# Byte-quantised first x tiles, unheld first loads and a new order of work in a fused cross-attention and feed-forward kernel

### What does this kernel compute?

```python
h = layernorm(x)
x = x + matmul(fake_quant(h, s1, z1), fake_quant(ctx, s2, z2))
h = layernorm(x)
logits = einsum('bsd,ed->bse', h, gate_w)               # 8 experts
weights, selected = top_k(logits, 2); weights = softmax(weights)
result = einsum('bsd,od->bso', h, base_w) + base_b
low = einsum('bsd,erd->ebsr', h, lora_A)                # rank 16
lora_out = einsum('ebsr,eor,bse->bso', low, lora_B, w_full)
x = x + result + 2.0 * lora_out
```

### What does the change do?

The first four x tiles are quantised straight into the low bytes of a float16 tile that holds 1024.0 everywhere; a float16 between 1024 and 1279 has the integer above 1024 in its low byte, so the tile then reads 1024 + q, and the eviction after the transpose takes off 1024 + 128. The separate cut of these tiles goes. The constant 1/scale is folded into the logarithm's scale and bias, so that the steps to a tile's factor and offset are four instead of six (five for tile 0). The products of the scales are computed by GpSimd instead of VectorE. The holds in the load queue are removed, and context tiles 0 and 1 are issued ahead of x tile 1. `low_and_gate` becomes one call for each of its eight steps; those of tiles 2 to 4, and a few others, stand singly between other products (tile 2 at the end of the diff), and the order of work is new on all engines. The diff, cut to its core (the rest is order):

```diff
+BYTE_ONE = 1024.0
...
+        def low_bytes(t):
+
+            return c1[:, t, :].bitcast(U8).rearrange("p (d two) -> p d two", two=2)[:, :, 0]
...
             def load_x(t):
                 if t >= TPB:
                     context_scaled(sp, t - TPB)
-                if t == 0:
-                    for h in range(2):
-                        cols = slice(h * HALF, (h + 1) * HALF)
-                        sp.dma_start(x_sb[:, 0, cols], x_d[0][:, cols]).then_inc(x_in[0] if h == 0 else x0_rest, 16)
-                    return
                 if t == TPB:
                     for i in range(2, TPB):
                         sp.wait_ge(zfix_added[i], 16)
-                if t == 2:
-                    sp.wait_ge(x0_rest, 16)
                 sp.dma_start(x_sb[:, t, :], x_d[t]).then_inc(x_in[t], 16)
 
+            def load_first(h):
+                cols = slice(h * HALF, (h + 1) * HALF)
+                sp.dma_start(x_sb[:, 0, cols], x_d[0][:, cols]).then_inc(x_in[0] if h == 0 else x0_rest, 16)
+
             def load_context(k):
-                if k == 0:
-
-                    sp.wait_ge(consts, 4 + E)
-                elif k == 1:
-
-                    sp.wait_ge(x0_rest, 16)
                 if k < TPB:
...
-            load_x(0)
+            load_first(0)
+            load_first(1)
+            load_context(0)
+            load_context(1)
             load_x(1)
-            for k in range(0, 4):
+            load_context(2)
+            load_context(3)
+            load_x(2)
+            for k in range(4, 7):
                 load_context(k)
-            for k in range(2, 4):
-                load_x(k)
-                load_context(k + 2)
-            for k in range(6, 9):
-                load_context(k)
-            load_w(0)
+            load_x(3)
+            load_context(7)
+            load_b()
+            load_ag()
+            for k in range(0, 5):
+                load_w(k)
+            load_context(8)
+            for k in range(5, 8):
+                load_w(k)
             load_context(9)
-            load_w(1)
-            load_ag()
-            load_w(2)
-            load_w(3)
+            load_x(4)
             load_context(10)
-            load_x(4)
-            for k in range(4, 8):
-                load_w(k)
-            load_b()
             load_context(11)
             load_x(5)
-            for k in range(12, 16):
-                load_context(k)
-            store(0, 0)
+            load_context(12)
             load_x(6)
             load_x(7)
+            load_context(13)
+            load_context(14)
             transpose_c1(4)
...
+            def square_constants():
+
+                pool.wait_ge(q_loaded, 16)
+                chain(pool.tensor_scalar(q_sq[:, 0:1], q_in[:, 0:1], q_in[:, 0:1], 1.0, ALU.mult, ALU.mult))
+                pool.tensor_scalar(q_sq[:, 1:2], q_sq[:, 0:1], EPS, 1.0, ALU.mult, ALU.mult).then_inc(pool_step, 1)
+                steps[0] += 1
+                chain(pool.tensor_scalar(q_sq[:, 2:3], q_sq[:, 0:1], -0.5, 1.0, ALU.mult, ALU.mult))
+                pool.tensor_scalar(ss, q_in[:, 0:1], q_in[:, 2:3], 1.0, ALU.mult, ALU.mult).then_inc(sq_ready, 1)
+
+            def quant_constants():
+                pool.wait_ge(q_ready, 1)
+                pool.wait_ge(sq_ready, 1)
+                chain(pool.tensor_scalar(ssd1, ss, q_d[:, 1:2], 1.0, ALU.mult, ALU.mult))
+                chain(pool.tensor_scalar(ssd2, ss, q_d[:, 3:4], 1.0, ALU.mult, ALU.mult))
+                pool.tensor_scalar(ssdd, ssd1, q_d[:, 3:4], float(S2), ALU.mult, ALU.mult).then_inc(ss_ready, 1)
...
+            square_constants()
             scale_context(2)
             scale_context(5)
+            quant_constants()
...
                 act.wait_ge(var_ready[ln], t + 1)
-                act.activation(ln_v[:, ln, t:t + 1], mv[:, ln, t, 1:2], ACT.Ln,
-                               bias=eps[:, :]).then_inc(logv_ready[ln], 1)
+                if ln == 0:
+
+                    if t == 0:
+                        act.wait_ge(sq_ready, 1)
+                    act.activation(ln_v[:, ln, t:t + 1], mv[:, ln, t, 1:2], ACT.Ln,
+                                   bias=q_sq[:, 1:2], scale=q_sq[:, 0:1]).then_inc(logv_ready[ln], 1)
+                else:
+                    act.activation(ln_v[:, ln, t:t + 1], mv[:, ln, t, 1:2], ACT.Ln,
+                                   bias=eps[:, :]).then_inc(logv_ready[ln], 1)
...
             def scale_x(t):
                 act.wait_ge(qb_ready, t + 1)
-                if t >= 2:
-                    act.wait_ge(c1_ready, t - 1)
-                act.activation(qx[:, t % 2, :], x_sb[:, t, :], ACT.Relu, bias=qb[:, t:t + 1],
+                if t < TPB:
+                    act.wait_ge(bytes_ready, t + 1)
+                    to = low_bytes(t)
+                else:
+                    if t >= TPB + 2:
+                        act.wait_ge(c1_ready, t - TPB - 1)
+                    to = qx[:, t % 2, :]
+                act.activation(to, x_sb[:, t, :], ACT.Relu, bias=qb[:, t:t + 1],
                                scale=qa[:, t:t + 1]).then_inc(qx_ready[t], 1)
 
             def take_c1t(t):
                 act.wait_ge(c1t_psum, t + 1)
                 act.activation(c1t[:, t].rearrange("p k m -> p (k m)"), ps_th, ACT.Copy,
-                               bias=-CENTRE if t == 0 else 0.0).then_inc(c1t_ready, 1)
+                               bias=-(BYTE_ONE + CENTRE)).then_inc(c1t_ready, 1)
 
             def zero_point_row(t):
-                act.wait_ge(c1_ready, t + 1)
-                act.activation(junk[:, :], c1[:, t % 4, :], ACT.Copy, bias=-CENTRE if t == 0 else 0.0,
+                if t < TPB:
+                    act.wait_ge(qx_ready[t], 1)
+                else:
+                    act.wait_ge(c1_ready, t - TPB + 1)
...
-            def quant_constants():
-                dve.wait_ge(q_ready, 1)
-                chain(dve.tensor_scalar(ss, q_in[:, 0:1], q_in[:, 2:3], None, ALU.mult))
-                chain(dve.tensor_scalar(ssd1, ss, q_d[:, 1:2], None, ALU.mult))
-                chain(dve.tensor_scalar(ssd2, ss, q_d[:, 3:4], None, ALU.mult))
-                dve.tensor_scalar(ssdd, ssd1, q_d[:, 3:4], float(S2), ALU.mult, ALU.mult).then_inc(ss_ready, 1)
...
             def x_constants(t):
 
-                sharpen(0, t)
-                if t == 0:
-                    dve.wait_ge(q_ready, 1)
-                if t == 0:
-                    chain(dve.tensor_scalar(qa[:, t:t + 1], rstd[:, 0, t:t + 1], q_rec[:, 0:1], None, ALU.mult))
-                    dve.tensor_scalar(qb[:, t:t + 1], mv[:, 0, t, 0:1], qa[:, t:t + 1], q_in[:, 1:2],
-                                      ALU.mult, ALU.subtract).then_inc(qb_ready, 1)
-                    return
-                chain(dve.tensor_scalar(qn[:, t:t + 1], rstd[:, 0, t:t + 1], q_rec[:, 0:1], -1.0, ALU.mult, ALU.mult))
-                dve.tensor_scalar(qa[:, t:t + 1], rstd[:, 0, t:t + 1], q_rec[:, 0:1], None,
-                                  ALU.mult).then_inc(dve_step, 1)
-                steps[0] += 1
-                dve.tensor_scalar(qb[:, t:t + 1], mv[:, 0, t, 0:1], qn[:, t:t + 1], q_in[:, 1:2],
-                                  ALU.mult, ALU.add).then_inc(qb_ready, 1)
-
-            def scale_first_x():
-                dve.wait_ge(qb_ready, 1)
-                dve.wait_ge(dve_step, steps[0])
-                dve.tensor_scalar(qx[:, 0, :], x_sb[:, 0, :], qa[:, 0:1], qb[:, 0:1],
-                                  ALU.mult, ALU.subtract).then_inc(qx_ready[0], 1)
+                g = r0[:, 0, t:t + 1]
+                dve.wait_ge(r0_ready[0], t + 1)
+                chain(dve.tensor_scalar(r_v[:, 0, t:t + 1], mv[:, 0, t, 1:2], EPS, g, ALU.add, ALU.mult))
+                chain(dve.tensor_scalar(r_h[:, 0, t:t + 1], r_v[:, 0, t:t + 1], g, q_sq[:, 2:3], ALU.mult, ALU.mult))
+                chain(dve.tensor_scalar(qa[:, t:t + 1], r_h[:, 0, t:t + 1], 1.5, g, ALU.add, ALU.mult))
+                dve.scalar_tensor_tensor(out=qb[:, t:t + 1], in0=mv[:, 0, t, 0:1], scalar=qa[:, t:t + 1],
+                                         in1=q_in[:, 1:2], op0=ALU.mult, op1=ALU.subtract,
+                                         reverse1=True).then_inc(qb_ready, 1)
+
+            def byte_ones(t):
+                dve.memset(c1[:, t, :], BYTE_ONE).then_inc(bytes_ready, 1)
+
+            def quantise_x(t):
+                dve.wait_ge(qb_ready, t + 1)
+                dve.wait_ge(bytes_ready, t + 1)
+                dve.tensor_scalar(low_bytes(t), x_sb[:, t, :], qa[:, t:t + 1], qb[:, t:t + 1],
+                                  ALU.mult, ALU.add).then_inc(qx_ready[t], 1)
 
             def cut_x(t):
                 dve.wait_ge(qx_ready[t], 1)
-                if t >= 4:
-                    dve.wait_ge(c1t_psum, t - 3)
-                    dve.wait_ge(rowsum_ready, t - 3)
-                if t == 0:
-                    dve.tensor_scalar(c1[:, 0, :], qx[:, 0, :], 0.0, QMAX, ALU.max, ALU.min).then_inc(c1_ready, 1)
```

(383 more changed lines are left out.)

131 lines of the change are left out of this document (65 added, 66 removed).

### What did one profiled run look like?

One profiled execution on the slowest core, in us unless ns is written; L12 is line 12 of the kernel. 1 busy time (PEld: TensorE's weight loads), 2 busy tenths in 40 slices (PEclk: granted clock), 3 DMA queues, 4 the chain that ended last, 5 costly groups with the idle time before them and its releaser, 6 DMA issues.

```text
span 171.0 us, 2357 instructions
## 1 busy us (share of the span) xinstructions
PE 161.2 (94%) x801; PEld 118.3 (69%) x801; DVE 120.0 (70%) x309; ACT 89.9 (53%) x140; POOL 16.4 (10%) x33
## 2 busy tenths in 40 slices
PE   5976699999999999999999999999999999999992
PEld 1323244578888888876888764876888888888881
DVE  0698799999999999977887698963286245505203
ACT  3188797856990588516157274415955708700000
POOL 3030212000020300022200030004004000000000
PEclk9999999999999999999999999999999999999999
DMA  3999999949999699364895609652993996200303
GB/s 81 390 385 421 370 383 357 249 84 362 403 394 283 150 242 305 70 108 78 153 276 111 77 11 201 115 103 53 199 122 46 202 238 254 94 29 2 123 0 123
DMA packets 22187, 32.69 MB, mean 191 GB/s; under 512 B 13856, under 2 KB 13856, under 8 KB 22176
## 3 DMA queue, kind: packets, MB, share of 16 engines
q1 hardware_dynamic: 20016, 25.20, 46.1%
q0 software_dynamic: 2016, 7.34, 23.2%
q10 hardware_dynamic: 144, 0.00, 0.0%
HBM read 22.05 MB, written 4.19 MB: 154 GB/s over the span
## 4 chain that ended last, share of the span: by engine, by line
PE 83%; DMA 8%; DVE 3%; SPq 2%; issue 1%; ACT 1%
PE ps_odd L1031 26%; PE ps_even L1031 26%; PE ps_att L977 10%; PE ps_g L1013 6%; DMA ring<-in_ctx 5%; DMA x_sb<-in_x 3%; PE ps_g L1016 2%; PE ps_even L977 2%; PE ps_t L958 2%; PE ps_even L1074 1%; PE ps_odd L1074 1%; PE ps_odd L1072 1%; PE ps_even L1073 1%; PE ps_odd L1073 1%; PE ps_even L1072 1%
## 5 line engine op out<-in xcount | busy, mean ns | idle before, releaser
L1031 PE MATMUL ps_even<-w_hi,yt 128*128 128x512 f32 x128 | 36.6, 395 | 0.0
L1031 PE MATMUL ps_odd<-w_hi,yt 128*128 128x512 f32 x128 | 36.4, 402 | 0.0
L1031 PEld LDWEIGHTS ps_odd<-w_hi,yt 128*128 128x128 f32 x128 | 23.6, 188 | 5.2
L1031 PEld LDWEIGHTS ps_even<-w_hi,yt 128*128 128x128 f32 x128 | 23.7, 188 | 5.1
L977 PE MATMUL ps_att<-c,c1t 128*128 128x512 f16 x96 | 23.0, 379 | 0.2 <-ACT c1t L420 0.2
L1031 PE MATMUL ps_even<-w_lo,yt 128*128 128x512 f32 x64 | 20.1, 392 | 0.0
L1031 PE MATMUL ps_odd<-w_lo,yt 128*128 128x512 f32 x64 | 18.8, 391 | 0.0
L1013 PE MATMUL ps_g<-ag,yt 128*128 128x272 f32 x64 | 16.5, 332 | 0.0
L977 PEld LDWEIGHTS ps_att<-c,c1t 128*128 128x128 f16 x96 | 8.8, 98 | 10.9 <-issue 1.8
L630 DVE BATCH_NORM_STATS2 stats<-x_sb 128x6 f32<-128x512 f32 x16 | 11.0, 686 | 5.1 <-DMA x_sb<-in_x 4.9
L408 ACT ACTIVATE qc<-ring,q_in,q_rec 128x1024 uint16<-128x1024 f32 x11 | 13.4, 1232 | 1.8 <-issue 1.0
(11 more groups left out here) (108 smaller groups left out, 251.4 us busy)
## 6 DMA issues: line engine op xcount, KB each, us to landing
ring<-in_ctx SPq DMA_DIRECT2D x12, 512.0 KB, 9.4
w_raw<-in_w_t SPq DMA_DIRECT2D x8, 512.0 KB, 7.0
x_sb<-in_base_b POOLq DMA_DIRECT2D x8, 512.0 KB, 6.4
out_x<-x_sb SPq DMA_DIRECT2D x16, 256.0 KB, 2.6
x_sb<-in_x SPq DMA_DIRECT2D x7, 512.0 KB, 5.3
x_sb<-zfix POOLq DMA_DIRECT2D x6, 512.0 KB, 5.9
x_sb<-in_ctx SPq DMA_DIRECT2D x4, 512.0 KB, 5.6
ag_raw<-in_ag_t SPq DMA_DIRECT2D x1, 544.0 KB, 7.6
```

Source lines behind the costliest of these rows:

```text
L1031: pe.matmul(ffn_bank[t % 2][h][:, :], rows_of(part, t, k), w[:, k, h * HALF:(h + 1) * HALF], start=start, stop=False)
```

### How long did it take before?

| | |
|---|---|
| median of 3 runs | 172.59 us (172.28 to 173.08) |
| span of the profiled execution | 171.0 us |
| busy: TensorE | 161.2 us (94%) |
| busy: VectorE | 120.0 us (70%) |
| busy: ScalarE | 89.9 us (53%) |
| busy: GpSimd | 16.4 us (10%) |
| chain that ended last | TensorE 83%, DMA 8%, VectorE 3% |
| moved by DMA | 32.69 MB, mean 191 GB/s |

### What did the forecast say?

TensorE was taken to set the end. Savings of 0.4 us (first tile), 2.3 us (early gaps) and 0.9 us (gate steps) summed to 3.6 us, so 169.0 us, range 166.6 to 171.6.

### What happened to the run time?

Faster: a run takes 0.83% less time than it did.

| | before | after |
|---|---|---|
| median | 172.69 us (172.28 to 173.52, 6 runs) | 171.28 us (171.01 to 171.67, 6 runs) |
| ratio, 95% interval | | 0.9917 [0.9897, 0.9937] |
| span of the profiled execution | 171.0 us | 168.9 us |

The kernel is faster by 1.4 us, where 3.6 us were forecast. In the traces the span falls by 2.1 us. The time of the kernel after stands 2.2 us above its span in every run, that of the kernel before about 1.9 us, so some 0.3 us of the gain are lost outside what the trace covers; no row says where.

What follows compares the result with a forecast made beforehand.

Steps and rivals of the forecast that it cites:

- the early gaps: TensorE's idle 3.4 us between 10 and 30 us, while VectorE is nearly full; two thirds were to be filled, 2.3 us.
- The condition: Filled gaps or a sooner first tile move all later work forward only if the engines feeding TensorE keep up; no size given.
- The way to a slower kernel: Without holds, x tile 0's second half lands late and full VectorE makes new gaps later: about 174 us; slower 0.12.
- The first tile: Before TensorE's start: the 0.43 us cut after quantisation and a 0.25 us small step go; 0.4 us counted.
- the allowance of some 0.3 us: In the first tile's quantisation, writing single bytes two apart may cost back part of the 0.43 and 0.25 us saved.
- The gate steps standing singly: Some 26 gate steps put singly between long matmuls on TensorE, covering weight loads: 1.4 us at best, 0.9 us counted.
- the second half of x tile 0: With no holds in the load queue, it was feared to land over 1 us later among the context loads.

### Why 3.6 us were forecast and 1.4 us came

The main cause is a stop of TensorE that the change made. ScalarE splits each of the eight w tiles (the tiles of `base_w`) and each half of a y tile (a tile of `x` after its second layernorm, turned) for TensorE, in the order of one list. The new load queue has the LoRA tile and context tile 8 ahead of the last three w tiles; context 8 also waits for a buffer before the queue goes on. In the kernel after, the last w tile landed 21.5 us after its issue, at 39.4 us, ScalarE stood at it in its list, and the half of y tile 1 behind it came so late that TensorE stood still for 1.62 us at 42.8 us. With only those two loads moved behind the w tiles the last one landed 3.9 us sooner, TensorE had no stop there, and the kernel took 169.39 us, a ratio of 0.9774 [0.9700, 0.9847] to the kernel before, where the kernel after took 171.28 us (0.9917): near the 169.0 us of the forecast. With only ScalarE's split of that y half put ahead of the splits of the last two w tiles the kernel took 170.34 us; a stop of 0.45 us then stood at the second half of the same tile.

On queues the Trainium skill ("DMA: Bandwidth & Descriptors", section on queues, rings and completion order) says that each DMA engine takes a queue's descriptors in ring order. The traces agree with that: with the DMA engines at a busy share of 1.01 to 1.06, the last w tile landed 3.9 us sooner when 1 MB, and the buffer's wait with it, was put behind it.

Point by point:

- Of the early gaps: "Whatever fills those gaps, or lets the first tile come sooner, moves the whole later work forward, as long as the engines that feed TensorE keep up." This is the step that failed. The condition was written down and then put at nothing: the sum took all 3.6 us to the end, though the diff moved the w loads and ScalarE's list as well. The condition did not hold, and the new stop took 1.62 us back. The way to a slower kernel named VectorE as the engine that would make new gaps; it was ScalarE, waiting for a load.
- The first tile was to come 0.4 us sooner: it came 0.82 us sooner (first transpose at 9.09 instead of 9.91 us). Writing bytes two apart cost nothing (0.82 us against 0.81 us for int16), so the allowance of some 0.3 us for it was wrong, to the good side; a fill ahead of the first tile's constants, and an earlier second half of x tile 0 (last point), were not counted. With the first tiles in two steps again, and no fills, the first transpose came at 9.65 us, so 0.56 of the 0.82 us are put down to the bytes with their fills.
- The early gaps between 10 and 30 us were to be filled by two thirds, 2.3 us: 3.43 us fell to 1.23 us, 2.2 us. The size was right, the reason only partly, so the close agreement is in part luck: VectorE was to lose about 3 us of work ahead of 25 us, but the fills of 1024.0, 0.91 us each, were not counted, and one of the three later cuts lay behind, at 26.09 us. Both parts of the change filled the gaps: with the holds of context tiles 0 and 1 put back the stops in that stretch sum to 2.3 us, and with the first tiles in two steps to 2.2 us.
- The gate steps standing singly were to save 0.9 us: a tile's eight steps and sixteen attention products take 5.10 us, and 5.36 us with the steps put together, so 0.8 us for three tiles. Right in size. That the saving is of weight loads which short products do not cover was read from the pace and not shown. The kernel with the steps of tiles 2 to 4 put together took 174.36 us, 3.1 us more than the kernel after, but there the new places made two stops (0.58 and 0.37 us), and the last w tile landed 1.1 us later, ahead of anything that the edit touches.
- The terms as the traces have them: -0.82 (start), -2.20 (early gaps), +1.62 (new stop), and -0.63 us for all the rest, in which the gate steps lie; together -2.03 us at TensorE's end. About 0.3 us of that are lost outside the span; where they lie stays open. The other 0.3 us down to the 1.4 us of the medians are no more than single executions differ by (171.01 to 171.67 us for the kernel after).
- Without holds, the second half of x tile 0 was feared to land over 1 us later: it did not. VectorE began on it at 5.34 us, against 5.68 us before.

Because the stop waits for a load and not for TensorE, it also hides what is done ahead of it. With the first tiles in two steps the kernel took 171.57 us, no different from the kernel after, and read alone that says that the bytes are worth nothing. With the same edit and the y half put ahead it took 171.65 us against 170.34 us, 1.3 us more. By the ratios to the kernel before (0.9918 against 0.9866) it is 0.9 us, with intervals that overlap; in the traces TensorE stands 1.6 us later behind the place of the stop (51.39 against 49.78 us). So the bytes are worth about 1 us or a little more once the stop is gone. The holds of context tiles 0 and 1, put back, cost 1.3 us even with the stop in place (172.61 us): the queue itself runs later, and the last w tile was issued 1.3 us and landed 1.2 us later. How far that landing is the holds' doing is open, since it also came 1.1 us later in one trace with no edit ahead of it.

### What carries over to other kernels?

When a change lets a bound engine start sooner, follow each of its later inputs back to the load that it hangs on, through the lists of the engines between; in a full queue that load lands when the loads ahead of it let it, and a gain ahead of it is absorbed there. Order a saturated load queue by when each tile is needed, and keep work that the bound engine waits for ahead of work that waits for a load in the same list. An edit that seems worth nothing may lie ahead of such a stop: measure it again with the stop removed.

### What did the runs show of the hardware?

- A fill of 1024 float16 words by VectorE took 0.91 us, more than the quantisation of 1024 float32 words to bytes (0.82 us). The Trainium skill ("VectorE: DVE Perf Modes", section "Zero memsets can be issued as uint32 (trn2)") says that a fill takes one cycle an element whatever its type; the row agrees in so far as the two-byte fill was no faster than the pass over as many four-byte words. No run here fills with another type.
- ScalarE's logarithm of one column took 0.37 to 0.39 us with its scale taken from a tile, and 0.29 us with a plain one.
- A pair of gate products, of 272 and of 136 columns, took TensorE 0.235 us in a row of its kind; between products of 512 columns the two took 0.12 and 0.06 us, and each of the long ones became about 0.01 us longer.
